# Cross-attention: row maxima of the scores in four equal chunks of 402 keys

### What does this kernel compute?

```python
B, T, TC, C, CC, H = 16, 256, 1601, 128, 64, 16
att = einsum("bhqd,bhkd->bhqk", q, k) * scale     # 16 heads, 256 x 1601 scores
out = einsum("bhqk,bhkd->bhqd", softmax(att, axis=-1), v)
```

### What does the change do?

The 1601 keys are cut into four chunks of 402 (the last begins at 1199 and overlaps the third by 5 keys) in place of three of 512 and a rest of 66. Each job is one matmul and one reduction of one head, one half of the queries and one chunk. A step has 32 jobs in place of 26; before, the last two held the rest of four heads each. `EARLY` goes from 6 to 8, so tiles 0 to 9 hold 2, 2, 3, 2, 3, 2, 2, 3, 2, 3 jobs and tiles 10 to 12 hold 2, 3, 3; before, all held 2, but tile 9 the two jobs of the rest.

```diff
     chunks = cuts(S, BANK)
-    REST = 66
-    max_jobs = [(qt, (hh,), c) for c in range(3) for qt in range(QT) for hh in range(HG)]
-    max_jobs += [(qt, tuple(range(HG)), 3) for qt in range(QT)]
+    MW = -(-S // 4) + -(-S // 4) % 2
+    max_cols = [min(c * MW, S - MW) for c in range(4)]
+    max_jobs = [(qt, hh, c) for c in range(4) for qt in range(QT) for hh in range(HG)]
     NM = len(max_jobs)
-    EARLY, MAX_SLOTS = 6, 10
+    EARLY, MAX_SLOTS = 8, 10
...
                 def score_maxima(g, slot_k, slot_q, some):
-                    for qt, heads, c in some:
-                        slot = take()
-                        a, n = (chunks[c][0], BANK) if c < 3 else (S - REST, REST)
-                        for j, hh in enumerate(heads):
-                            ins = mm(psA[:, slot, j * n:j * n + n],
-                                     QS[0:MAX_AT, slot_q, g if small else 0, hh, qt * P:qt * P + P],
-                                     KS[0:MAX_AT, slot_k, g if small else hh, a:a + n], start=True, stop=True)
-                        ins.then_inc(full[slot], 1)
+                    for qt, hh, c in some:
+                        slot, a = take(), max_cols[c]
+                        mm(psA[:, slot, 0:MW], QS[0:MAX_AT, slot_q, g if small else 0, hh, qt * P:qt * P + P],
+                           KS[0:MAX_AT, slot_k, g if small else hh, a:a + MW], start=True, stop=True).then_inc(full[slot], 1)
...
                 def take_maxima(some):
-                    for qt, heads, c in some:
+                    for qt, hh, c in some:
                         job = ring.take()
-                        n = BANK if c < 3 else REST
                         dve.wait_ge(full[job[0]], filled(job))
-                        src = psA[:, job[0], 0:len(heads) * n].rearrange("p (h n) -> p h n", n=n)
-                        nc.vector.tensor_reduce(maxima[:, qt, heads[0]:heads[0] + len(heads), c], src, AX.X,
+                        nc.vector.tensor_reduce(maxima[:, qt, hh, c:c + 1], psA[:, job[0], 0:MW], AX.X,
                                                 ALU.max).then_inc(free[job[0]], 1)
```

### What does the profiler show before the change?

How to read it: one execution, slowest core, us unless ns; L and a number is a source line. 1 busy time by engine, 2 the same in 40 slices (tenths; PEclk the granted TensorE clock), 3 DMA queues, 4 the chain that set the end, 5 groups by cost and what they waited for, 6 DMA issues and landing times. The chain is left out here.

```text
span 5960.8 us, 116259 instructions
## 1 busy us (share of the span) xinstructions
PE 4842.1 (81%) x39915; PEld 3034.7 (51%) x39915; DVE 3887.0 (65%) x8213; ACT 2704.3 (45%) x3488; POOL 1902.5 (32%) x1318
## 2 busy tenths in 40 slices
PE   5985999999999955159986499999999999997432
PEld 4653555555555544136664256555555565554212
DVE  5765877787878734656663566666666666663468
ACT  2542555555555522124443155555555555554220
POOL 1220000000000022224551266656666666664000
PEclk9996999999999976569998599999999999998765
DMA  1112221212121101257750244334443444431000
GB/s 59 60 42 65 46 68 39 67 40 66 41 70 36 33 4 39 50 132 166 164 114 4 62 102 103 102 97 104 105 102 97 103 103 103 103 100 32 4 0 14
DMA packets 318123, 423.16 MB, mean 71 GB/s; under 512 B 95110, under 2 KB 196363, under 8 KB 315531
## 3 DMA queue, kind: packets, MB, share of 16 engines
q1 hardware_dynamic: 316298, 409.38, 28.0%
q10 hardware_dynamic: 1280, 6.56, 0.4%
HBM read 160.55 MB, written 97.80 MB: 43 GB/s over the span
## 5 line engine op out<-in xcount | busy, mean ns | idle before, releaser
L1807 DVE TENSOR_REDUCE c_maxima<-c_psA 128x1 f32<-128x512 f32 (+1 forms) x3328 | 2076.8, 665 | 723.4 <-PE c_psA L1581 675.1
L1446 ACT ACTIVATE YT<-c_psS 128x1024 f32<-128x1024 f32 (+1 forms) x1664 | 1634.3, 1021 | 1300.4 <-PE c_psS L1607 641.0
L1581 PE MATMUL c_psA<-c_KS,c_QS 96*128 96x512 f32 (+1 forms) x4096 | 1251.2, 393 | 116.6 <-DVE c_KP L1784 51.3
L1362 POOL TENSOR_TENSOR c_sums<-c_sums,YT 128x1024 f32<-128x1024 f32 x448 | 1063.9, 2375 | 96.1 <-POOL c_sums L1362 76.5
L1581 PEld LDWEIGHTS c_psA<-c_KS,c_QS 96*128 96x128 f32 x4096 | 661.9, 191 | 542.6 <-issue 259.7
L1624 PE MATMUL c_psO<-YT,XO 128*32 128x256 f32 (+1 forms) x9984 | 770.2, 389 | 2.2 <-ACT YT L1446 1.8
L1611 PE MATMUL c_psS<-c_QS,c_KS 98*128 98x256 f32 (+1 forms) x3328 | 506.3, 290 | 13.5 <-issue 11.9
L1607 PE MATMUL c_psS<-c_QS,c_KS 98*128 98x512 f32 (+1 forms) x1664 | 495.6, 410 | 7.9 <-issue 7.6
L1611 PEld LDWEIGHTS c_psS<-c_QS,c_KS 98*128 98x128 f32 (+1 forms) x3328 | 443.6, 186 | 91.0 <-issue 47.2
L1624 PEld LDWEIGHTS c_psO<-YT,XO 128*32 128x32 f32 (+1 forms) x9984 | 234.5, 108 | 352.2 <-issue 241.3
L879 DVE TENSOR_REDUCE a_neg_max<-a_psA 128x2 f32<-128x512 f32 (+1 forms) x448 | 283.6, 686 | 113.7 <-PE a_psA L677 112.7
(11 more groups left out here) (288 smaller groups left out, 6096.0 us busy)
## 6 DMA issues: line engine op xcount, KB each, us to landing
c_KS<-c_KP SPq DMA_DIRECT2D x1536, 64.0 KB, 2.0
c_KS<-c_KP SPq DMA_DIRECT2D x768, 72.1 KB, 2.1
c_KS<-c_k_parts SPq DMA_DIRECT2D x48, 800.5 KB, 11.0
c_k_parts<-c_KP SPq DMA_DIRECT2D x16, 1601.0 KB
a_KS<-a_k_parts SPq DMA_DIRECT2D x48, 512.0 KB
a_QS<-a_q_parts SPq DMA_DIRECT2D x48, 512.0 KB
c_QS<-c_q_parts SPq DMA_DIRECT2D x192, 128.0 KB
c_q_parts<-c_QP SPq DMA_DIRECT2D x80, 256.0 KB
```

What stands on the lines that cost most here:

```text
L1362: nc.gpsimd.tensor_tensor(sums[:, :, :], before, E[:, (k * KT + q) % ER, :, :], ALU.add).then_inc(added, 1)
L1446: nc.scalar.activation(E[0:n, (k * KT + kt) % ER, :, :], psS[0:n, (k * KT + kt) % SR, :, :], ACT.Exp, scale=scale).then_inc(exped, 1)
L1581: ins = mm(psA[:, slot, j * n:j * n + n], QS[0:MAX_AT, slot_q, g if small else 0, hh, qt * P:qt * P + P], KS[0:MAX_AT, slot_k, g if small ...
L1807: nc.vector.tensor_reduce(maxima[:, qt, heads[0]:heads[0] + len(heads), c], src, AX.X, ALU.max).then_inc(free[job[0]], 1)
```

### How long did it take before?

| | |
|---|---|
| median of 3 runs | 5969.64 us |
| profiled execution, its own time | 5962.49 us |
| its span | 5960.8 us |
| PE busy in the span | 4842.1 us (81%) |
| DVE busy in the span | 3887.0 us (65%) |
| 600 to 900 us (in c0): PE busy, DVE busy, granted clock | 292.34 us, 237.18 us, 1.00 |
| 4000 to 5300 us (in c1): PE busy, DVE busy, granted clock | 1242.09 us, 855.38 us, 1.00 |
| DVE waiting for the maxima's matmuls (L1581) | 675.1 us, 676 times |

### Did it help?

The edit cost 1.8% of the run time.

The changed kernel takes 6080.16 us (median of 4 runs, 6071.49 to 6085.38) against 5969.37 us for the kernel before, a ratio of 1.0183 (95% interval 1.0166 to 1.0201): 111 us slower. The profiled execution took 6085.38 us, its span is 6083.7 us.

The account below looks back on a forecast made before the run. TensorE was taken to set the pace in both cross-attention calls. About 1.0 us lost at the turn less 0.3 us elsewhere gave net 0.6 to 0.7 us a step, about 80 us over 128 steps: 6050 us, range 5985 to 6100.

Parts of the forecast that it names:

- the turn of a step: Where one step passes to the next: late reductions delay the casts, and TensorE leaves the following triple about 1.0 us later.
- the other tiles: Tiles away from the turn: VectorE's longer reductions fit into idle time there, and 0.3 us a step comes back.
- the group after the rows: Jobs following the maxima rows: formerly a pair, now a triple needing the second cast's slot, free near 711.3 instead of the first's.
- the extra work of VectorE: Reductions of the maxima: 32 of about 575 ns cost near 0.7 us a step more, fitting into idle time except at the turn.
- Pricing the second call like the first: Second cross-attention call: same order, so priced alike at 0.6 to 0.7 us a step; 128 x 0.63 is about 80 us.
- TensorE's saving of columns: Score matmuls for the maxima: 7.6 us become 7.1 us, saving 0.5 us a step, some 65 us, if nothing waits.
- The strongest way to the other side: Three-slot ring hides the late casts, so 0.5 us a step remains saved: about 5905 us; chance of faster 0.14.

### Why was the prediction right in its direction and short in its size?

The kernel became 111 us slower; 80 us had been forecast, in a range that holds the measured time. That it does owes something to luck: the turn of a step cost 0.16 to 0.34 us less than forecast, and the 0.3 us that the other tiles were to give back mostly did not come.

**The main cause** is the time for which VectorE holds the three PSUM slots of the ring through which TensorE hands it the jobs of the maxima. The change puts 32 reductions of 570 ns a step through the ring instead of 24 of 684 and two of 434, 0.96 us a step more by their durations, and hands many of them over in groups of three that fill it. TensorE waits for a free slot, and all its later work stands behind that wait. The number that shows it: with the reductions cut to half their columns and TensorE's work untouched, the changed kernel fell from 6080.16 to 5893.64 us, the kernel before from 5969.37 to 5866.78 us, though VectorE was relieved by nearly the same amount in both (841 and 834 us of busy time). So 84 of the 111 us between them go when VectorE is relieved.

**The turn: right in mechanism and nearly in size.** The turn is tiles 9 to 11 of a step, where the chunks' maxima are joined, made into rows, and copied by VectorE with two casts. Forecast was that the casts begin 0.47 us later, that the group after the rows, now a triple, needs the slot of the second cast, and that TensorE leaves it about 1.0 us later. Measured in a step of the first call (c0), from the start of tile 9's group: the casts begin 0.25 us later, the third job starts 0.06 us after the second cast ends, and TensorE leaves it 0.82 us later (after 5.37 us instead of 4.55). As means of 58 steps, the groups of the turn and the rows hold TensorE 0.66 us a step longer in c0 and 0.84 us in the second call (c1). That triples there cost time by themselves is shown by the kernel before with its wide chunks and only its jobs regrouped into triples: 23 us slower.

**The other tiles: the step that failed.** Forecast was that they give back 0.3 us a step, since the extra work of VectorE fits into its idle time away from the turn. By the timelines the groups of maxima there give back 0.08 us in c0 and 0.09 us in c1, and against that the projections of keys, queries and values, whose jobs use the same ring, wait longer for reductions: 0.15 and 0.47 us a step more in waits over 0.15 us, 0.10 and 0.24 us with every gap counted. In one such place a triple fills all three slots and the projection of the values behind it waits 0.32 us. By the steps themselves, all that lies outside the turn costs 0.29 us more in c0 (a step grew by 0.95 us) and gives back 0.06 us in c1 (it grew by 0.78). An engine that is idle on average is not idle when the slot is needed. The sum of VectorE's extra work was wrong too: the forecast has near 0.7 us a step, its own durations (684, 440 and 575 ns) make 1.1 us, and measured are 0.96 us by durations and 0.36 us of busy time, since neighbours overlap. Nothing else was worked out from that term but that it fits into idle time. Nor was the loss bound to the turn: with no triple at the turn the kernel still took 6050.57 us, since triples in other tiles then make TensorE wait there.

**Pricing the second call like the first** held for its sum (c0 became 64.5 us longer, c1 52.1 us) but not for its parts: c1 projects keys, queries and values in every step, c0 only in some, so the triples of c1 meet more projections.

**TensorE's saving of columns is there, but hidden.** Forecast was 0.5 us a step, 65 us in all, if nothing waits. With half reductions and only pairs in tiles 9 to 12 the narrow chunks came out 31 us faster than the wide ones with half reductions (5835.4 against 5866.78 us). The strongest way to the other side, a ring that hides the late casts, did not come about: 117.0 us of waits of the maxima's matmuls and their weight loads end with a cast, 33.8 us before.

**A loss that was not forecast: the clock.** In seven steps of c0 that take some 1.5 us more than their like (four of 27.4 us instead of 25.9, three of 29.2 instead of 27.7), about 11 us in all, TensorE ran partly at its lower level. Windows of the changed kernel in one of them (us; PE, PEld, DVE, ACT, POOL busy; granted clock, DMA share, GB/s):

```profile
1059.00:1067.00 8.00, 7.29 (x46) 3.90 (x46) 7.08 (x19) 3.06 (x4) 2.54 (x2) 0.79 0.00 0
1067.00:1078.00 11.00, 10.78 (x87) 6.85 (x86) 7.49 (x18) 4.90 (x5) 0.00 (x0) 1.00 0.01 1
```

The PE rows in the first of them:

```profile
1060.74 0.93 PE L1581 MATMUL c_psA<-c_KS,c_QS 96*128 96x402 f32 x2 [0.57 <-DVE c_maxima L1803]
...
1063.77 1.94 PE L1622 MATMUL c_psO<-YT,XO 128*32 128x256 f32 x16
...
1068.12 1.07 PE L1622 MATMUL c_psO<-YT,XO 128*32 128x256 f32 x16
```

The granted clock is 0.79 over 8 us, a mixture of its levels of 1.2 and 2.4 GHz; the same 16 matmuls take 1.94 us there and 1.07 us after it rose. Ahead of it TensorE had waited 0.57 us for a reduction. With no triple at the turn, or with the reductions halved, none of these seven lengthenings appears; that the wait brought the clock down is argued from the order, and no run isolates it.

**What stays open.** How the 84 us divide between the added 0.96 us of reduction time and the bunching into triples. No run kept 32 jobs at VectorE's total of before, and a ring of four slots was not tried.

The Trainium skill, *Perfetto Trace Analysis* (Optimization Strategy), says: "**Consistent bubbles** — the same gap repeating for a stretch of the kernel on the engine that should be saturated — can mean there isn't enough SBUF/PSUM for the next tile to be allocated". The trace agrees as far as the gaps go: waits of TensorE for a reduction return step after step, 187.2 us in all. That a fourth slot would remove them no run here shows.

The Trainium skill, *VectorE: DVE Perf Modes* (The TRN2 errata), has 120 cycles and one for each element for an operand in PSUM, at 0.96 GHz. An estimate by it is 544 ns for 402 columns and 658 ns for 512; the trace has 570 and 684, so the slope agrees, and for the fixed part, 26 ns longer here, the measurement decides.

### What carries over to other kernels?

Where one engine hands work to another through a short ring, a job's price is not its share of the busy time but how long it keeps its slot when the next job asks for it: a group that fills the ring makes whatever comes next wait, be it another kind of job. Before cutting work into more and smaller jobs, count the jobs that stand together against the slots, and look at each consumer behind such a group; moving the group moved most of the wait here, 30 of 111 us came back. To learn what a consumer costs, shorten its work by the same amount in both kernels and leave everything else: what goes of the difference between them is the price of its slots, whatever its busy share says.

### What did the runs show of the hardware that was not expected?

A VectorE reduction of fp32 from PSUM took 360 ns for 201 columns, 418 for 256, 570 for 402 and 684 for 512: one line of 1.04 ns a column and some 151 ns fixed. So four reductions of 402 last 2280 ns where three of 512 and a quarter of the rest's 434 last 2160 ns. Neighbours overlap: two reductions of 402 back to back took 1.06 us and three 1.54 us, 0.48 us for each one more.

The kernel before, too, gains 102.6 us when its reductions are halved, although, in a stretch of c0 with whole reductions, VectorE is busy 79% of the time and TensorE 97%. Of the waits that this removes, some stand inside busy lines: the length of a group includes the time in which its later matmuls wait, as in the pair after the maxima rows in c0, 0.99 us instead of 0.62.
